# Mask row built at the start, GpSimd's first subtraction ahead of its DMA issue, self-attention scores as three rounded products

**Trace summary.** The page is one execution under the profiler, slowest core; times in us unless marked ns, Lnnn a source line. Parts: engine busy times, 40 slices in busy tenths (PEclk is TensorE's granted clock), DMA queues, the critical chain, the costliest instruction groups (busy, mean ns, idle before and its releaser), DMA issues.

```text
span 390.2 us, 7529 instructions; the slowest of 8 cores (384.1 to 390.3 us)
## 1 busy us (share of the span) xinstructions
PE 363.6 (93%) x2664; PEld 307.7 (79%) x2664; DVE 238.2 (61%) x515; ACT 202.7 (52%) x689; POOL 166.3 (43%) x129
## 2 busy tenths in 40 slices
PE   7699999808999999999999999999999999989996
PEld 5578888708889997777889789878777886878796
DVE  6547875895755345777647654325637776577543
ACT  4736663306735354666468444442446665375342
POOL 1393283892082957257312464927111546200200
PEclk9989999966999999999999999999999999999999
DMA  7999983799159778964585159797111420000000
GB/s 206 312 278 260 297 262 122 247 322 344 47 208 325 231 251 233 315 219 133 179 262 173 54 165 328 238 290 250 54 63 58 152 75 35 15 0 3 1 2 27
DMA packets 20919, 68.61 MB, mean 176 GB/s; under 512 B 2834, under 2 KB 4754, under 8 KB 20882
## 3 DMA queue, kind: packets, MB, share of 16 engines
q1 hardware_dynamic: 12674, 41.40, 36.9%
q0 software_dynamic: 7056, 25.69, 19.7%
q10 hardware_dynamic: 1152, 1.05, 1.0%
HBM read 42.18 MB, written 0.26 MB: 109 GB/s over the span
## 4 chain that ended last, share of the span: by engine, by line
PE 84%; DVE 7%; issue 4%; ACT 2%; POOL 1%; DMA 1%; DVEq 0%; POOLq 0%; ACTq 0%
PE O_ps L332 9%; PE T L443 6%; PE A L278 5%; PE A L279 4%; PE A L285 4%; PE Q L278 4%; PE S L429 4%; PE Q L285 4%; PE Q L279 4%; PE S L551 4%; PE T L611 3%; DVE maskrow L1112 3%; PE M L429 2%; PE S L521 2%; PE S L637 2%
## 5 line engine op out<-in xcount | busy, mean ns | idle before, releaser
L1347 POOL TENSOR_TENSOR W<-stage,W 128x1024 fp32r<-128x1024 f32 x51 | 120.6, 2374 | 28.6 <-DMA W<-stage 28.0
L1332 POOL DMA_DIRECT2D W<-stage x49 | 27.8, 567 | 112.1 <-PE A L285 44.1
L954 ACT ACTIVATE S<-S,negmax 128x77 f32<-128x77 f32 x104 | 31.1, 302 | 25.5 <-DVE negmax L1194 23.1
L278 PE MATMUL Q<-hTh,W 128*128 128x256 f32 x128 | 35.9, 310 | 1.8 <-ACT hTh L797 1.8
L1315 POOL TENSOR_TENSOR rstd<-veps,halves 128x2 f32<-128x2 f32 x10 | 7.2, 725 | 60.3 <-DVE veps L1059 60.3
L851 ACT ACTIVATE S<-S,negmax 128x256 f32<-128x256 f32 x66 | 29.8, 453 | 5.8 <-DVE negmax L1132 5.8
L279 PE MATMUL Q<-hTh,W 128*128 128x256 f32 x128 | 32.3, 282 | 0.0
L551 PE MATMUL S<-kT,qkT 128*128 128x156 f32 x96 | 19.0, 323 | 13.3 <-DVE prob L1235 13.3
L774 ACT ACTIVATE probT<-T 128x512 f32<-128x512 f32 x24 | 14.4, 599 | 29.4 <-PE T L443 29.4
L774 ACT ACTIVATE oTh<-O_ps 128x256 fp32r<-128x256 f32 (+1 forms) x36 | 15.8, 439 | 23.3 <-PE O_ps L332 21.1
L443 PEld LDWEIGHTS T<-ident,prob 128*128 128x128 f32 x192 | 20.5, 140 | 9.2 <-DVE prob L1148 6.1
(11 more groups left out here) (219 smaller groups left out, 990.3 us busy)
## 6 DMA issues: line engine op xcount, KB each, us to landing
stage<-w_in SPq DMA_DIRECT2D x54, 512.0 KB, 6.2
W<-stage POOLq DMA_DIRECT2D x49, 512.0 KB, 6.5
W<-w_in SPq DMA_DIRECT2D x20, 384.0 KB, 10.4
W<-w_in SPq DMA_DIRECT2D x8, 512.0 KB, 9.0
bias<-bias_in ACTq DMA_DIRECT2D x7, 128.0 KB, 6.9
bias<-bias_in SPq DMA_DIRECT2D x2, 128.0 KB, 5.1
mln<-mln_in SPq DMA_DIRECT2D x2, 128.0 KB, 5.6
out<-X SPq DMA_DIRECT2D x2, 128.0 KB, 1.8
```

What stands on the lines that cost most here:

```text
L278: nc.tensor.matmul(o, lhs[0], rhs[0], start=(n in starts), stop=False, skip_group_check=True)
L954: e = nc.scalar.activation(scores, scores, ACT.Exp, bias=negmax[:, u, i:i + 1], accum_out=sums[:, u, i:i + 1])
L1332: pool.dma_start(high(i), staged(i)).then_inc(high_loaded[n % NSTAGE], 16)
L1347: nc.gpsimd.tensor_tensor(low(i), staged(i), high(i).bitcast(F32), ALU.subtract).then_inc(pool_split, 1)
```

**Starting point.**

- time, median of 3 runs: 392.76 us (391.29 to 393.97)
- the profiled execution's own time: 393.89 us
- its span, slowest core (all cores): 390.3 us (384.1 to 390.3)
- busy TensorE: 363.6 us, 93%
- busy VectorE: 238.2 us, 61%
- busy ScalarE: 202.7 us, 52%
- busy GpSimd: 166.3 us, 43%
- TensorE by fortieths of the span, tenths busy: 7699999808999999999999999999999999989996
- granted TensorE clock by fortieths, tenths: 9989999966999999999999999999999999999999

**Reference program.**

```python
def block(x, context):                    # blocks 0, 1, 3: 16 heads of 64
    h = layer_norm(x, ln1);  x = attention(h, h, wq, wk, wv, wo, bo) + x         # "self"
    h = layer_norm(x, ln2);  x = attention(h, context, ...) + x                  # "cross", 77 keys
    p = layer_norm(x, ln3) @ ff_w1 + ff_b1
    a, gate = p[..., :1024], p[..., 1024:]
    return (a * gelu(gate)) @ ff_w2 + ff_b2 + x                                  # "ff"

def block2(x, context, mask):             # "masked": 8 heads of 256, 77 keys
    score = where(mask != 0, (x Wq)(context Wk)^T / 16, -inf)
    out = (softmax(score) (context Wv)) Wo + x
    return layer_norm(out) * gamma + beta
```

**Change tried.** The mask row is loaded by a DMA of its own, issued by ScalarE's queue right after `x`, and VectorE builds it after the first half of its first weight split. The masked phase makes the eight products of the mask row ahead of all its score products. GpSimd subtracts a chunk that ScalarE has rounded before it issues the rounding DMA of a later chunk, where it issued that DMA first; ScalarE rounds chunk V1 before it copies the first values. In the self phases ScalarE rounds queries and keys (`qkh`), VectorE writes the differences (`qkl`, two more instructions per pair), and TensorE makes the scores in three fp32r passes in place of one float32 product. In the ff phases the first unit's gate and up products alternate.

```diff
...
@@ -354,7 +354,7 @@
             if p > 0:
-                pe.wait_ge(s["qk_copied"], PAIRS * r + p)
+                pe.wait_ge(s["qk_split"], PAIRS * r + p)
             if p == 0:
...
@@ -424,10 +424,15 @@
             halves_ = [slice(0, DH), slice(DH, 2 * DH)]
-            for j in range(JT):
-                for hh, i in enumerate(halves_):
-                    m = nc.tensor.matmul(headbank[(2 * p + hh) % 3][:, j * SEQ:(j + 1) * SEQ], qkT[i, u, j * P:(j + 1) * P],
-                                         qkT[i, u, SEQ:2 * SEQ], start=True, stop=True)
+
+            for n, (q, k) in enumerate(((qkh, qkh), (qkl, qkh), (qkh, qkl))):
+                if n == 1:
+                    pe.wait_ge(s["qk_split"], PAIRS * r + p + 1)
+                for j in range(JT):
+                    for hh, i in enumerate(halves_):
+                        m = nc.tensor.matmul(headbank[(2 * p + hh) % 3][:, j * SEQ:(j + 1) * SEQ],
+                                             q[i, u, j * P:(j + 1) * P], k[i, u, SEQ:2 * SEQ],
+                                             start=(n == 0 and j == 0), stop=(n == 2), skip_group_check=True)
             m.then_inc(s["s_ready"], 1)
@@ -679,10 +684,14 @@
             if i == 0:
-                low = product_early(pe, terms, 1, *hT_there(g), starts=(0, KT))
+
+                there = [[signal for signal in part for half in range(2)] for part in hT_there(g)]
+                low = product_early(pe, [terms[half * KT + k] for k in range(KT) for half in range(2)], 1, *there,
+                                    starts=(0, 1))
+                low[-2].then_inc(s["g_ready"], 1)
             else:
                 low = product_early(pe, terms[:KT], 1, (), ()) + product_early(pe, terms[KT:], 1, (), ())
-            low[KT - 1].then_inc(s["g_ready"], 1)
+                low[KT - 1].then_inc(s["g_ready"], 1)
             low[-1].then_inc(s["a_ready"], 1)
@@ -715,21 +724,14 @@
                 pe.wait_ge(fold_done, MPAIRS * 2)
-                pe.wait_ge(mask_ready, 3)
-            if u >= 2:
-
-                pe.wait_ge(fold_done, MPAIRS * 3 + 2)
             for j in range(JT):
...
                         pe.wait_ge((xT_by_act, xT_by_dve)[k], 1)
-                    nc.tensor.matmul(o, xT[:, k, j * P:(j + 1) * P],
-                                     mkT[:, 4 * u + 2 * k:4 * u + 2 * k + 2, :].rearrange("p i c -> p (i c)"),
-                                     start=(j == 0 and k == 0), stop=False, skip_group_check=True)
-
-                m = nc.tensor.matmul(o, ones[:, :], maskrow[:, :, :].rearrange("p e c -> p (e c)"), start=False, stop=True,
-                                     skip_group_check=True)
+                    m = nc.tensor.matmul(o, xT[:, k, j * P:(j + 1) * P],
+                                         mkT[:, 4 * u + 2 * k:4 * u + 2 * k + 2, :].rearrange("p i c -> p (i c)"),
+                                         start=False, stop=(k == KT - 1), skip_group_check=True)
             m.then_inc(s["s_ready"], 1)
@@ -753,6 +755,19 @@
+        def mask(u):
+
+            if u == 0:
+                pe.wait_ge(mask_ready, 3)
+            if u == 2:
+                pe.wait_ge(fold_done, MPAIRS * 3 + 2)
+            for j in range(JT):
+                nc.tensor.matmul(scorebank[u][:, j * 2 * KEYP:(j + 1) * 2 * KEYP], ones[:, :],
+                                 maskrow[:, :, :].rearrange("p e c -> p (e c)"), start=(j == 0), stop=False,
+                                 skip_group_check=True)
+
+        for u in range(MPAIRS):
+            mask(u)
         scores(0)
@@ -832,11 +847,11 @@
-        def qk_copy(p):
+        def qk_high(p):
             act.wait_ge(s["qk_ready"], PAIRS * r + p + 1)
             after(act, s["s_ready"], PAIRS * r + p - 1)
-            nc.scalar.activation(qkT[:, p % 2, 0:SEQ], bankQ[:, 0:SEQ], ACT.Copy, scale=SCALE)
-            copy(qkT[:, p % 2, SEQ:512], bankQ[:, SEQ:512]).then_inc(s["qk_copied"], 1)
+            nc.scalar.activation(qkh[:, p % 2, 0:SEQ], bankQ[:, 0:SEQ], ACT.Copy, scale=SCALE)
+            copy(qkh[:, p % 2, SEQ:512], bankQ[:, SEQ:512]).then_inc(s["qk_high"], 1)
@@ -858,15 +873,16 @@
-        qk_copy(0)
+        qk_high(0)
         if g == 0:
             act_split(act, BY_SCALAR[2])
+        if g == 0:
+            act_split(act, BY_SCALAR[3])
         v_copy(0)
         if g == 0:
-            act_split(act, BY_SCALAR[3])
             act_split(act, BY_SCALAR[4])
         exps(0)
-        qk_copy(1)
+        qk_high(1)
         exps(1)
...
@@ -1104,7 +1120,8 @@
-        dve.wait_ge(consts_loaded, 32)
+        dve.wait_ge(mask_loaded, 16)
+        dve.wait_ge(consts_made, 2)
         for e in range(2):
@@ -1155,11 +1172,19 @@
+        def qk_low(p):
+            dve.wait_ge(s["qk_high"], PAIRS * r + p + 1)
+            nc.vector.scalar_tensor_tensor(qkl[:, p % 2, 0:SEQ], bankQ[:, 0:SEQ], SCALE, qkh[:, p % 2, 0:SEQ].bitcast(F32),
+                                           ALU.mult, ALU.subtract)
+            minus(qkl[:, p % 2, SEQ:512], bankQ[:, SEQ:512], qkh[:, p % 2, SEQ:512]).then_inc(s["qk_split"], 1)
+
+        qk_low(0)
         if g == 0:
...
         maxima(1)
+        qk_low(1)
         normalise(0)
@@ -1172,13 +1197,13 @@
                 normalise(2 * p + 2)
+            if p + 2 < PAIRS:
+                qk_low(p + 2)
         dve_o_low(dve, s, r, PAIRS - 1)
...
         dve_hT_low(dve, g + 1)
-        if g == 0:
-            dve_mask(dve)
@@ -1336,8 +1361,8 @@
-            for later in (chunks[n:n + 3] if n == 0 else chunks[n + 2:n + 3]):
-                if later not in BY_SCALAR:
+            if i not in BY_SCALAR:
+                for later in (chunks[n:n + 3] if n == 0 else chunks[n + 2:n + 3]):
                     high_load(later)
@@ -1345,6 +1370,9 @@
             nc.gpsimd.tensor_tensor(low(i), staged(i), high(i).bitcast(F32), ALU.subtract).then_inc(pool_split, 1)
+            if i in BY_SCALAR:
+
+                high_load(chunks[n + 2])
         if len(chunks) <= 2:
@@ -1380,8 +1408,7 @@
                             .then_inc(bias_loaded[n], 16)
-                    sp.dma_start(ffb[:, :, :], ffb_in).then_inc(consts_loaded, 16)
-                    sp.dma_start(maskint[:, :], mask_in).then_inc(consts_loaded, 16)
+                    sp.dma_start(ffb[:, :, :], ffb_in).then_inc(ffb_loaded, 16)
                     for n in range(2):
@@ -1411,6 +1438,7 @@
             act.dma_start(X[:, 1, :], x_tiles[:, 1, :]).then_inc(x_loaded[1], 16)
+            act.dma_start(maskint[:, :], mask_in).then_inc(mask_loaded, 16)
             act.wait_ge(warm_made, 1)
@@ -1431,6 +1459,7 @@
             dve_split(dve, BY_VECTOR[0])
+            dve_mask(dve)
             dve_split(dve, BY_VECTOR[1])
```

More of the change, by code:

```diff
@@ L170, in build @@
     x_loaded = [sem("x_loaded0"), sem("x_loaded1")]
-    ln_loaded, ctx_loaded, consts_loaded, mln_loaded = [
-        sem(n) for n in ("ln_loaded", "ctx_loaded", "consts_loaded", "mln_loaded")]
+    ln_loaded, ctx_loaded, ffb_loaded, mask_loaded, mln_loaded = [
+        sem(n) for n in ("ln_loaded", "ctx_loaded", "ffb_loaded", "mask_loaded", "mln_loaded")]
     consts_made, mask_ready, warm_made = sem("consts_made"), sem("mask_ready"), sem("warm_made")
@@ L190, in build @@
     for kind, names in {
-        "self": "qk_ready qk_copied v_ready v_by_act v_by_dve s_ready max_ready exp_done sum_inv p_norm "
+        "self": "qk_ready qk_high qk_split v_ready v_by_act v_by_dve s_ready max_ready exp_done sum_inv p_norm "
                 "pT_ready pT_by_act pT_by_dve o_ready o_high o_split o_step",
@@ L415, in scores @@
         def scores(p):
-            pe.wait_ge(s["qk_copied"], PAIRS * r + p + 1)
+            pe.wait_ge(s["qk_high"], PAIRS * r + p + 1)
             if p == 0:
@@ L876, in act_self @@
             if p + 2 < PAIRS:
-                qk_copy(p + 2)
+                qk_high(p + 2)
             if p + 1 < PAIRS:
@@ L1002, in act_ff @@
         if r == 0:
-            act.wait_ge(consts_loaded, 32)
+            act.wait_ge(ffb_loaded, 16)
         def gelu(i):
```

**Outcome.** The edit saved 3.0% of the run time.

The changed kernel takes 381.13 us (median of 4 runs, 379.79 to 381.71). Against the kernel before the ratio is 0.9701, with a 95% interval of 0.9648 to 0.9755: faster, by 11.6 us of 392.8 by the medians, where 21.8 had been forecast. The time lies above the range of 366 to 378 us. Runs in which the cores of a die ran at a lower clock are left out of every comparison here. Beside the experiments the kernel before took 391.4 to 394.7 us.

What follows compares the result with a forecast made beforehand. TensorE was taken to bound the kernel except at the start and behind the mask row, where VectorE holds everything up. Sum: 392.8 - 15 - 2.5 - 3.5 - 1 = 370.8 us; predicted 371 us, 8 in 10 between 366 and 378.

Steps and rivals of the forecast that it cites:

- Mask: First cross phase: its maxima queue behind the 12.68 us mask-row multiply; made near 11 us it costs about 1 us; gain 15 us.
- Start: Start of the kernel: GpSimd can start V1's low part near 14.5 us in place of 17.2; gain 2.5 us.
- Scores: Self phases: twelve half-array fp32r products take about 0.85 us against 1.06; 0.15 to 0.2 us per pair, 24 pairs, 3.5 us.
- Mask products together: Masked phase: placing the eight mask products together should give 1 us.
- The other order of the first unit's products in the ff phase: Ff phases: the changed order was said to be worth nothing that could be seen.
- The way to end slower: Half products one after another (13 us), mask row stalling as long in its new place (15 us): about 402 us; slower 0.02.

**Why the prediction was wrong.**

The main cause of the outcome: the mask row no longer stalls VectorE. Before, the 1x156 multiply took 6.9 to 12.7 us on the eight cores while GpSimd subtracted back to back beside it, and TensorE idled 12.1 us on the slowest core. Now it takes 0.23 us, and the first cross phase takes 26.0 us in place of 41.3. But 10.7 of these 15.3 us were given back right behind it, and that is about the 10.1 us by which the forecast of 371 us was missed.

- **Mask, forecast 15 us.** The saving in the phase was read rightly: 41.3 us became 26.0. The step that failed was to carry the whole 15 us on to the end. It rested on the premise that TensorE bounds everything but the start and the stall, and so put at nothing what GpSimd had still to do. GpSimd has nine subtractions to make in that phase before it gets to the reciprocal root of the next norm. Before the change it had 47.9 us from root to root for them and waited 17.2 us of it for TensorE. Now it needed 39.1 us, and its last two subtractions waited for DMA engines that are 0.96 to 1.05 busy. The root came at 102.14 us on the slowest core, 7.0 us behind the start of VectorE's instruction that releases it (0.35 us before the change). TensorE idled 6.5 us there and then ran 8 us at a granted clock of 0.50 (1.2 GHz), which made the ff phase 28.9 us long in place of 24.7. Gap and half clock together are 10.7 us, so 4.6 us are left of the 15.3. From the slowest core of before to that of after, the lead was 139.7 - 131.0 = 8.7 us at the next root, the start and the first self phase (4.3 us shorter) included.
- **That the order of GpSimd takes it back** is shown by runs. With the roots of the first ff and the second self phase moved ahead of subtractions, and GpSimd waiting until the normalised rows are written, the changed kernel took 373.9 and 374.7 us: 6.8 us of the 10.1 missed. With the first of these roots moved and that wait alone, it took 380.2 and 380.8 us, as the next root then came 2.7 to 4.3 us behind the instruction that releases it. With 28 idle products on TensorE in the gap, the ff phase took 24.6 to 24.7 us from its first transposes on, on all cores, and the kernel 376.1 to 379.3 us, so the half clock is a cost of its own. Of the rest of the 10.1 us, the trace with two roots moved shows a like gap: on its three slowest cores GpSimd's addition of the bias stands behind a subtraction that waits for its DMA, TensorE idles 1.6 us, and the next phase takes 58.4 to 58.5 us in place of 55.5. No run took that gap away, and how far the weight stream itself would let GpSimd go was not isolated.
- **Mask made late again**, the rest of the change kept: 383.0 us, 1.8 us more by the medians and 3.5 by the ratios to the kernel before, whose intervals overlap. There the instruction stalled on two cores of eight (12.7 and 9.9 us) and took 0.23 us on the others, where GpSimd stood waiting for a DMA. The two stalled cores had the longest spans, 381.1 and 380.8 us against 373.3 to 377.6.
- **Start, forecast 2.5 us.** Right at the place and lost later. The V1 products start 2.07 us earlier and run at the full clock, so that the last one starts 3.6 us earlier (20.18 us against 23.79). But with the old start in the changed kernel the time was 380.3 and 381.8 us, no worse as far as two runs can tell: a late root swallows what is gained ahead of it.
- **Scores, forecast 3.5 us.** The mechanism held, the size was a little less. Twelve half-array fp32r products take 0.91 us side by side where eight float32 records took 1.06. The step per pair fell from 5.22 to 5.06 us. The second and third self phases became 0.9 us shorter each on most cores (the second from 56.4 to 55.5 us on all), less than the eight times 0.16 us of their loop; three times 0.9 us would be 2.8 us, an estimate. With the float32 scores back the kernel took 382.9 and 383.1 us, 1.9 us more by the medians.
- **Mask products together, forecast 1 us.** They gave 1.6 us. On core 0 the masked phase takes 11.02 us from its first transpose to its first value product (239.85 to 250.87 us), before 12.62 (249.03 to 261.65); cores 2, 3 and 5 show the same. The other order of the first unit's products in the ff phase was put at nothing, and is: from its root to the transposes of the masked phase the second ff phase takes 24.18 us on core 0, before 24.17. On the slowest core a root 1.4 us behind its releasing instruction takes back 1 us of this.
- **The way to end slower** did not come: the half-array fp32r products do run side by side, and the mask row found GpSimd idle at 11.6 us. Its sum of 402 us was also too long: twelve products at 0.117 us are 1.40 us, 0.35 us per pair over the 1.06 of before and not 0.5, so 8 us and not 13.

The terms were each read in their own stage, and added as if nothing else were near its limit. The page of before had the DMA engines at 0.7 or more in nine of the first ten fortieths of the span, which should have raised the question.

**What to carry to other kernels.**

When a stall of 15 us is taken away, ask what ran during it and who will now be late: here GpSimd's rounding and subtracting of weights, which used the stall to get ahead. A short instruction that everyone waits for (a root of two columns, 0.7 us) must not stand in an in-order queue behind work that waits for DMAs. And the cost of the new gap is the gap and the half clock behind it.

**What the runs showed of the hardware.**

A short VectorE instruction can be held up by GpSimd through several GpSimd instructions. The 1x156 multiply took 6.92, 9.81 or 12.68 us by core, in steps of about 2.9 us, one subtraction and one DMA issue of GpSimd; it took 0.23 us where GpSimd was idle or waiting. On each of the eight cores it had started while GpSimd issued a DMA between two subtractions, and it ended 0.1 us behind the end of a later subtraction. On cores 0, 4 and 5 GpSimd went on subtracting back to back behind that, so it was not a break in GpSimd's run that let VectorE through, as the prediction had it. A 128x256 `tensor_scalar` from SBUF to SBUF took 2.43 us beside a subtraction and 0.41 us alone. VectorE's instructions that read PSUM kept their time beside the same subtractions (the 128x512 normalisation 0.69 us). The Trainium skill, SBUF — State Buffer, section "Who interferes with whom", says that a VectorE instruction in a two-port mode and a GpSimd instruction share a pair of ports, and that the second one is blocked until the first ends. The traces agree that it is blocked, and differ in how long: the stall ran through two to four subtractions, an addition and the DMA issues between them, not through one instruction. Why it ended at the subtraction at which it did stays open.

TensorE's granted clock fell to 0.50 behind idle times of 1.9, 2.7 and 6.5 us, and the phase behind was longer (58.6 us against 55.5 behind the 2.7 us, 28.9 against 24.7 behind the 6.5). With two roots moved, it fell behind 1.6 us on cores 1, 3 and 5, and stayed at 1.00 behind 1.7 us on core 0. The Trainium skill, TensorE: Matmul & The Clock Gate, section "Part 1: The HAM clock gate", gives two levels, 1.2 and 2.4 GHz, for the idle and the busy array, and the rows agree: a 256-column fp32r product started every 0.21 us at a clock of 0.50 and every 0.12 us at 1.00.
